# Message passing on a graph: where VectorE takes the places of a merge turn's eight tiles from

## The chip, the cores and the metric

The kernel runs on one core of one Trainium2 chip. The metric is the device time of one execution in microseconds (us), as the median of several runs.

## The reference

100,000 nodes with 32 features, 50,000 edges (src to dst, sorted by dst) with 32 features each. Two layers, each behind a layer norm and a relu:

```python
h = maximum(layernorm(x), 0)
e = concat(h[src], h[dst], edge_attr)
x = x + maximum(segment_max(relu(e @ W1 + b1) @ W2 + b2, dst), h)
h = maximum(layernorm(x), 0)
x = x + segment_sum(h[src], dst) / maximum(degree(dst), 1)
```

An empty segment's maximum is minus infinity, so such a node gets h. The change concerns the last line alone: how the sums over edges are added to the node rows that lie in SBUF.

## The kernel before

**Sizes.** Edges are taken in J = 49 groups of 1024, each of NB = 8 chunks of 128 edges, so C = 392 chunks. Nodes are taken in NT = 196 tiles of 512; a tile is TW = 128 columns of the SBUF tensor `nodes` ([128 partitions, 128 columns] f32).

**Merge steps.** As edges are sorted by dst, chunks and tiles are walked together, as in a merge: step s adds what chunk a(s) contributes to tile t(s), and a(s) + t(s) = s as long as neither has run out. There are M = 74 turns of eight steps, 592 in all; the last turn does four. For one step VectorE makes a one-hot matrix `pick` (128 x 512, bf16: which edge of the chunk belongs to which node of the tile), ScalarE copies the chunk's three bf16 parts into `step_rows` (L1092), TensorE makes twelve small matmuls (L1203) into PSUM, and VectorE adds the 128 x 128 result to the tile in `nodes`. A turn has two halves f of four steps, each with a PSUM bank of its own.

**The table.** In the prologue VectorE works a(s) and t(s) out as rows of f32 (`a_b`, `t_b`), and packs each turn's eight chunk numbers into one word of 32 bits in `steps`, [1, 74]: nine bits for the first, three bits each for how far the others are past it (L620 to L630). Later an engine's sequencer reads the word into a register (`step_word`, a load whose line in the profile is L304), shifts and masks a field out of it and adds it to the first (`chunk_of`), and VectorE's sequencer takes that from 8i + n and multiplies by 128 to have the tile's column (`tile_of`). ScalarE does the first part for itself, in `bring_rows`.

**Phases.** A prologue and a table phase (to about 280 us), a dense layer norm of all nodes, a second phase over the 49 groups (edge network and running maximum) and a third phase over the 49 groups (from about 1020 us). POOL gathers rows by indirect DMA throughout (L509), eight gathers a group: x by dst, augmented x by src, and in the third phase the running maxima by src into a ring of RING = 3 buffers `xs`. POOL may refill a buffer of the ring once VectorE has used it (`best_ready`).

**The third phase on VectorE** (`edge_values`, L910 to L938): for group j, layer norm of the group's rows, and between its steps a merge turn: `sum_turn(j - 1)` (L893), which reads the word of turn j - 2 and then, tile by tile, adds turn j - 2's result (`add_tile`, L868 to L873) and makes turn j - 1's pick (`picks`, L690 to L696). Ahead of each add VectorE waits until the add before it is complete (semaphore `added`), and ahead of each half's first for TensorE's `sum_ready`. Groups 0 to 11 and group 48 are written out, 12 to 47 are a loop whose body holds six. After group 48 comes `sum_turn(48)`, written out.

**The drain** (L955 to L967): turns 48 to 73 have no group to go with them. All is written out, and the order is written by hand: add of tile n, registers for the next chunk (`compute_val`, L964), pick of turn t + 1's tile n (L882), registers for the next place (`place_of`, `lower_ap`, L877), the wait, the next add (L891). At a turn's end comes the load of the next turn's word. TensorE starts half f of turn t + 1 when turn t's four adds of that half and turn t + 1's four picks are done and ScalarE has brought the rows; ScalarE starts on these when turn t's half is summed. SP stores finished tiles, two groups of four a turn, when `added` allows.

Code of VectorE's drain:

```python
for t in range(J - 1, M):
    for n in range(NB if t < M - 1 else HALF):
        add_at(t, n, place)
        if t == M - 1 and n == HALF - 1:
            break
        tn, nn = (t, n + 1) if n < NB - 1 else (t + 1, 0)
        word = step_word(dve, tn) if nn == 0 else word
        dve.compute_val(chunk_of(word, nn))
        if t + 1 < M - 1 or t + 1 < M and n < HALF:
            pick_at(t + 1, n)
        place = place_of(tn, nn, word)
```

Of the kernel before, what the change touches and what calls it, by code (L numbers as in the profile page):

```python
# [8 lines left out]
I32 = mybir.dt.int32  # L9
ALU = mybir.AluOpType  # L10
# [7 lines left out]
NB = 8  # L18
# [4 lines left out]
HALF = 4  # L23
# [4 lines left out]
def used(eng, signal, count):  # L28

    if not (isinstance(count, int) and count == 0):  # L30
        eng.wait_ge(signal, count)


def gnn_kernel(nc, x, src, dst, edge_attr, W1, b1, W2, b2, out):
# [10 lines left out]
    J = -(-E // GE)  # L45
# [4 lines left out]
    NT = -(-N // TILE)  # L50
    LASTP = (N - (NT - 1) * TILE) // H4
    TG = HALF
    M = -(-(C + NT - 1) // NB)
    STEPS = M * NB
# [7 lines left out]
    TW = H4 * D  # L62
# [16 lines left out]
    with ExitStack() as ctx:  # L79
        def sb(name, shape, dt=F32):  # L80
            return ctx.enter_context(nc.sbuf_tensor(name, shape, dt))

        def sem(name):
            return ctx.enter_context(nc.semaphore(name))

        def sems(name, n=SLOTS):
            return [sem(f"{name}{u}") for u in range(n)]


        nodes = sb("nodes", [P, (NT + HALF - 1) * TW])  # L90
        edges = sb("edges", [P, C * 3 * D // 2])
        node_of = sb("node_of", [P, TILE], F16)
        rel = sb("rel", [P, STEPS])
        rdeg = sb("rdeg", [P, C])
        idx = sb("idx", [P, C], I32)
        steps = sb("steps", [1, M], I32)
        pick = sb("pick", [P, 2, HALF, TILE], BF16)
        xs_mem = sb("xs", [P, RING * EW])
        scr = sb("scr", [P, 2816])
# [24 lines left out]
        a_b, t_b = (nodes[:, o + k * SB * P:o + k * SB * P + STEPS] for k in range(2))  # L124
# [12 lines left out]
        top = [C * D]  # L137
# [29 lines left out]
        at = tiny[:, 72:72 + 2 * SB].rearrange("p (w j) -> p w j", w=2)  # L167
# [97 lines left out]
        pick2_ready, sum_ready, added = sems("pick2_ready"), sems("sum_ready"), sem("added")  # L265
# [5 lines left out]
        def cols(v, at, n):  # L271
            return v[:, at:at + n] if isinstance(at, int) else v[:, bass.ds(at, n)]
# [28 lines left out]
        def step_word(eng, i):  # L301

            row = steps[0:1, i:i + 1] if isinstance(i, int) else steps[0:1, bass.ds(i, 1)]
            _, v = nc.values_load_multi_w_load_instructions(  # L304
                row, engines=(eng.engine,), min_val=0, max_val=(1 << FIELD + (NB - 1) * BITS) - 1,
                skip_runtime_bounds_check_because="the word was packed from these fields")
            return v[0]

        def more_of(word, n):
            return word >> (FIELD + (n - 1) * BITS) & ((1 << BITS) - 1) if n else 0  # L310

        def chunk_of(word, n):
            first = word & ((1 << FIELD) - 1)
            return (first + more_of(word, n) if n else first).with_bounds(min_val=0, max_val=C - 1)

        def tile_of(word, i, n, top=NT - 1):
            return (i * NB + n - chunk_of(word, n)).with_bounds(min_val=0, max_val=top)

        def pairs(eng, turn, turns=TURNS):
            turn(0, SLOTS)  # L320
# [233 lines left out]
        def _(dve):  # L554
            chain = [0]

            def link(ins):
                chain[0] += 1
                ins.then_inc(prep, 1)
                dve.wait_ge(prep, chain[0])  # L560
# [50 lines left out]
            for w, v in enumerate((a_b, t_b)):  # L611
                for ps, o, n in at_ps[w]:
                    n = min(n, STEPS - o)
# [14 lines left out]
            for n in range(1, NB):  # L628
                link(dve.tensor_tensor(step_bits[:, :, 0] if n < NB - 1 else steps[:, :],
                                       a_row[:, :, 0] if n == 1 else step_bits[:, :, 0], step_bits[:, :, n], ALU.bitwise_or))  # L630
            dve.sem_inc(table_ready, 1)

            link(dve.tensor_tensor(same_prev, dst_rows, prev_rows, ALU.is_equal))
            dve.tensor_scalar(penalty, same_prev, 1.0, BIG, ALU.subtract, ALU.mult)
            for q in range(4):
                v = same_prev[:, q * GE // 4:(q + 1) * GE // 4]
# [7 lines left out]
            one = one_ps[0:J, :].to_broadcast([J, GE])  # L644
# [47 lines left out]
            def picks(i, f, table, done, before_each=lambda q: None, more=True):  # L692
                for q in range(HALF):
                    before_each(q)
                    if more:
                        ins = dve.tensor_scalar(pick[:, f, q, :], node_of[:, :],  # L696
                                                cols(table, i * NB + (f * HALF + q), 1), None, ALU.is_equal)
                if more:
                    ins.then_inc(done[f], 1)
# [165 lines left out]
                dve.wait_ge(cand_out[u], 16 * (TURNS - u))  # L865
            dve.wait_ge(y_in, 16 * YEARLY)

            def add_tile(t, f, q, word):  # L868
                if q == 0:
                    dve.wait_ge(sum_ready[f], t + 1)  # L870
                used(dve, added, t * NB + (f * HALF + q))
                v = cols(nodes, tile_of(word, t, f * HALF + q, NT) * TW, TW)
                dve.tensor_tensor(v, v, sum_ps[f][:, q * TW:(q + 1) * TW], ALU.add).then_inc(added, 1)  # L873

            def place_of(t, n, word):
                v = cols(nodes, tile_of(word, t, n, NT) * TW, TW)
                dve.lower_ap(v)  # L877
                return v

            def pick_at(t, n):  # L880
                f, q = n // HALF, n % HALF
                ins = dve.tensor_scalar(pick[:, f, q, :], node_of[:, :], rel[:, t * NB + n:t * NB + n + 1], None, ALU.is_equal)  # L882
                if q == HALF - 1:
                    ins.then_inc(pick2_ready[f], 1)

            def add_at(t, n, v):
                f, q = n // HALF, n % HALF
                if q == 0:
                    dve.wait_ge(sum_ready[f], t + 1)
                dve.wait_ge(added, t * NB + n)  # L890
                dve.tensor_tensor(v, v, sum_ps[f][:, q * TW:(q + 1) * TW], ALU.add).then_inc(added, 1)  # L891

            def sum_turn(i, halves=2):  # L893
                word = None if isinstance(i, int) and i == 0 else step_word(dve, i - 1)
                for f in range(2):
                    if word is None:
                        picks(i, f, rel, pick2_ready)
                    else:
                        picks(i, f, rel, pick2_ready, lambda q: add_tile(i - 1, f, q, word), f < halves)
                    yield  # L900

            def third_part(j):
# [49 lines left out]
                pass  # L952
            for _ in sum_turn(J - 1):
                pass
            word = step_word(dve, J - 1)  # L955
            place = place_of(J - 1, 0, word)
            for t in range(J - 1, M):
                for n in range(NB if t < M - 1 else HALF):
                    add_at(t, n, place)
                    if t == M - 1 and n == HALF - 1:  # L960
                        break
                    tn, nn = (t, n + 1) if n < NB - 1 else (t + 1, 0)
                    word = step_word(dve, tn) if nn == 0 else word
                    dve.compute_val(chunk_of(word, nn))  # L964
                    if t + 1 < M - 1 or t + 1 < M and n < HALF:
                        pick_at(t + 1, n)
                    place = place_of(tn, nn, word)  # L967

        @block.scalar
        def _(act):  # L970
# [261 lines left out]
```

## Time and profile before

| | |
|---|---|
| median of three runs | 1651.43 us (1649.07 to 1651.75) |
| the profiled execution | 1652.12 us |
| its span, first to last instruction | 1650.3 us |
| VectorE busy | 1252.1 us, 3605 instructions |
| POOL busy | 1121.7 us, 1188 instructions |
| TensorE busy, mean granted clock | 712.0 us, 0.648 of full speed |

A row of a timeline is: start, duration, engine, line, operation, what it writes and reads. In brackets stands the engine's idle time before it and what ended it; "issue" is time in which it waited for nothing that the profile shows. A name with a q (DVEq) is the engine's sequencer: loads of registers, register arithmetic, waits. One such operation is not counted as busy time of the engine. An engine's duration is longer than its stride: the next instruction starts while the one before is still finishing.

### The profile page before, as it was taken

How to read it: one execution, taken by the hardware profiler on the slowest of the kernel's cores; microseconds unless marked ns; L12 is line 12 of the kernel's file. 1: busy time of each engine (PE TensorE's matmuls, PEld its weight loads, DVE VectorE, ACT ScalarE, POOL GpSimd, SP SyncE). 2: the span in 40 equal slices, each digit the busy share in tenths (PEclk: the TensorE clock that was granted, in tenths of full speed). 3: DMA queues.
4: the chain of work that ended last, by engine and by line, in shares of the span. 5: the costliest groups of instructions: out<-in, count | busy, mean ns of one | idle time of the engine just before them, and what ended most of it. 6: DMA issues, size and time to landing. Idle time of an engine off the chain costs nothing.

```text
span 1650.3 us, 34896 instructions
## 1 busy us (share of the span) xinstructions
PE 712.0 (43%) x8542; PEld 498.9 (30%) x8558; DVE 1252.1 (76%) x3605; ACT 399.6 (24%) x1228; POOL 1121.7 (68%) x1188
## 2 busy tenths in 40 slices
PE   4678875000044336556555664222222222322565
PEld 2323332000032224444444442122222222222565
DVE  8589998889973347776776774688777887887898
ACT  0000001553221112222222221233333333333443
POOL 7777777777777777777777773777777777775000
PEclk9999998555575556776777766555555555555555
DMA  4264001884243336666666666322222222221244
GB/s 54 55 174 124 14 14 34 212 208 128 48 80 66 65 68 118 118 121 110 121 125 111 122 114 121 85 55 57 53 52 52 52 52 52 52 52 39 64 126 122
DMA packets 467571, 143.87 MB, mean 87 GB/s; under 512 B 312537, under 2 KB 467259, under 8 KB 467504
## 3 DMA queue, kind: packets, MB, share of 16 engines
q1 hardware_dynamic: 395594, 109.59, 28.6%
q0 software_dynamic: 37632, 19.54, 9.1%
q10 hardware_dynamic: 34278, 14.16, 3.1%
q14 instruction: 63, 0.52, 0.1%
q8 instruction: 4, 0.07, 0.0%
HBM read 81.69 MB, written 61.48 MB: 87 GB/s over the span
## 4 chain that ended last, share of the span: by engine, by line
POOL 67%; issue 25%; DVEq 3%; DVE 3%; DMA 1%; PE 1%; ACT 0%; POOLq 0%; SPq 0%; ACTq 0%
POOL xs L509 23%; POOL edges L509 22%; POOL nodes L509 22%; DVEq L964 1%; DVEq L877 1%; DVE nodes L891 1%; DMA edges<-in_dst 1%; DVE pick L882 1%; PE bank L1182 1%; DVEq L304 0%; DMA nodes<-x_and_last_edge,idx 0%; DVE nodes L873 0%; PE bank L1186 0%; DMA xs<-running_max,idx 0%; DVEq L873 0%
## 5 line engine op out<-in xcount | busy, mean ns | idle before, releaser
L509 POOL DMA_INDIRECT xs<-running_max,idx x392 | 376.0, 959 | 141.6 <-issue 119.2
L509 POOL DMA_INDIRECT edges<-in_x,edges x392 | 373.3, 952 | 126.8 <-issue 124.1
L509 POOL DMA_INDIRECT nodes<-x_and_last_edge,idx x392 | 370.6, 945 | 124.6 <-issue 124.6
L1203 PE MATMUL bank<-step_rows,pick 128*128 128x32 bf16 x7056 | 211.8, 188 | 418.1 <-DVE pick L696 349.1
L1182 PE MATMUL bank<-nodes,scr 128*128 128x256 f32 x588 | 240.8, 592 | 316.3 <-DVE nodes L800 316.3
L1203 PEld LDWEIGHTS bank<-step_rows,pick 128*128 128x128 bf16 x7056 | 200.4, 104 | 429.8 <-ACT step_rows L1092 230.5
L1182 PEld LDWEIGHTS bank<-nodes,scr 128*128 128x128 f32 x588 | 175.1, 307 | 378.2 <-issue 192.0
L696 DVE TENSOR_SCALAR pick<-node_of,edges 128x512 bf16<-128x512 f16 x592 | 176.8, 363 | 15.5 <-PE bank L1154 7.4
L1154 PE MATMUL bank<-pick,edges 128*128 128x512 bf16 x576 | 150.3, 384 | 45.3 <-DVE pick L696 44.1
L1092 ACT ACTIVATE step_rows<-edges 128x96 bf16 x588 | 148.1, 283 | 73.7 <-PE bank L1203 60.6
L696 DVE TENSOR_SCALAR pick<-node_of,rel 128x512 bf16<-128x512 f16 x392 | 140.4, 359 | 0.0
L873 DVE TENSOR_TENSOR nodes<-nodes,bank 128x128 f32 x384 | 109.6, 285 | 37.4 <-issue 21.1
L778 DVE TENSOR_REDUCE bank<-nodes 128x8 f32 (+1 forms) x49 | 20.9, 427 | 131.1 <-DMA nodes<-x_and_last_edge,idx 131.0
L1186 PE MATMUL bank<-nodes,scr 128*128 128x256 f32 x196 | 64.4, 457 | 118.7 <-ACT nodes L1060 117.9
L1154 PEld LDWEIGHTS bank<-pick,edges 128*128 (+1 forms) x592 | 56.1, 97 | 138.0 <-issue 94.4
L1186 PEld LDWEIGHTS bank<-nodes,scr 128*128 128x128 f32 x196 | 37.6, 213 | 149.1 <-ACT nodes L1060 144.0
L1052 ACT ACTIVATE nodes<-nodes 128x8 int32 (+1 forms) x49 | 10.5, 214 | 288.2 <-DMA nodes<-x_and_last_edge,idx 288.2
L918 DVE TENSOR_TENSOR bank<-xs,scr 128x256 f32<-128x256 f32 x49 | 21.3, 435 | 68.8 <-DMA xs<-running_max,idx 55.0
L882 DVE TENSOR_SCALAR pick<-node_of,rel 128x512 bf16<-128x512 f16 x196 | 69.2, 353 | 4.3 <-issue 1.7
L996 ACT ACT_TABLE_LOAD x1 | 1.3, 1283 | 279.9 <-DVE bank L739 279.9
L1081 ACT ACTIVATE edges<-bank 128x256 f32 (+1 forms) x49 | 18.8, 383 | 176.1 <-DVE bank L938 176.1
L891 DVE TENSOR_TENSOR nodes<-nodes,bank 128x128 f32 x204 | 57.5, 282 | 3.1 <-issue 1.7
(147 smaller groups left out, 1098.0 us busy)
## 6 DMA issues: line engine op xcount, KB each, us to landing
x_h_gain_of_edge<-nodes SPq DMA_DIRECT2D x147, 128.0 KB, 3.1
scr<-x_h_gain_of_edge SPq DMA_DIRECT2D x49, 384.0 KB
x_and_last_edge<-scr ACTq DMA_DIRECT2D x48, 264.0 KB, 3.0
nodes<-segment_masks SPq DMA_DIRECT2D x98, 128.0 KB
nodes<-in_x SPq DMA_DIRECT2D x48, 256.0 KB
out<-nodes SPq DMA_DIRECT2D x48, 256.0 KB
x_plus_h<-nodes SPq DMA_DIRECT2D x35, 256.0 KB, 2.9
nodes<-x_plus_h SPq DMA_DIRECT2D x35, 256.0 KB, 5.8
```

Source lines behind the costliest of these rows:

```text
L509: pool.indirect_dma_start(rows(k), None, table, bass.IndirectOffsetOnAxis(ap=index[:, c:c + 1], axis=0)).then_inc(landed, 16)
L696: ins = dve.tensor_scalar(pick[:, f, q, :], node_of[:, :], cols(table, i * NB + (f * HALF + q), 1), None, ALU.is_equal)
L778: dve.tensor_reduce(both[:, 0], XS, AX_X, ALU.add)
L873: dve.tensor_tensor(v, v, sum_ps[f][:, q * TW:(q + 1) * TW], ALU.add).then_inc(added, 1)
L882: ins = dve.tensor_scalar(pick[:, f, q, :], node_of[:, :], rel[:, t * NB + n:t * NB + n + 1], None, ALU.is_equal)
L891: dve.tensor_tensor(v, v, sum_ps[f][:, q * TW:(q + 1) * TW], ALU.add).then_inc(added, 1)
L918: dve.tensor_tensor(best, rows2[r], pk[u][:, :, 1], ALU.max).then_inc(best_ready, 1)
L1092: ins = act.activation(step_rows[:, f, q, :], cols(parts, chunk_of(word, f * HALF + q) * (3 * D), 3 * D), ACT.Copy)
L1154: ins = pe.matmul(t_ps[b][:, :], cols(mark, i * NB + (n - b * P), P), pick[:, f, q, :], start=begin and n == 0, stop=end and n == NB - 1)
L1182: ins = pe.matmul(hid_ps[:, w * EW:(w + 1) * EW], w1_sb[:, o, w, :], v, start=o == 0, stop=o == 2)
L1186: ins = pe.matmul(msg_ps, w2_sb[:, w, :], hid[:, w * EW:(w + 1) * EW], start=w == 0, stop=w == 1)
L1203: ins = pe.matmul(sum_ps[f][:, (q * H4 + h) * D:(q * H4 + h + 1) * D], pick[:, f, q, h * P:(h + 1) * P], step_rows[:, f, q, w * D:(w + 1) ...
```

## The change

A new table `places`, [1, 592] int32, holds 128 t(s), the column of each step's tile. One more operation of VectorE in the prologue makes it. VectorE's merge turns read a turn's eight entries by `places_of`, one load of eight registers, and use them as they are; no shift, mask, addition, subtraction or product is left to the sequencer but that to an address in bytes. In the drain the load for turn t + 1 is no longer at the end of turn t but after its fourth add, ahead of the fourth pick, so that two sets of eight registers are alive there. `compute_val` is gone. ScalarE still reads the packed word, which stays.

```diff
+        places = sb("places", [1, STEPS], I32)
...
-        def tile_of(word, i, n, top=NT - 1):
-            return (i * NB + n - chunk_of(word, n)).with_bounds(min_val=0, max_val=top)
+        def places_of(eng, i):
+
+            row = places[0:1, i * NB:(i + 1) * NB] if isinstance(i, int) else places[0:1, bass.ds(i * NB, NB)]
+            _, v = nc.values_load_multi_w_load_instructions(
+                row, engines=(eng.engine,), min_val=0, max_val=(NT - 1) * TW,
+                skip_runtime_bounds_check_because="a tile is at most the last one")
+            return v
...
+            link(dve.tensor_scalar(places[:, :], t_b[0:1, :], float(TW), None, ALU.mult))
             dve.sem_inc(table_ready, 1)
...
-            def add_tile(t, f, q, word):
+            def add_tile(t, f, q, at):
...
-                v = cols(nodes, tile_of(word, t, f * HALF + q, NT) * TW, TW)
+                v = cols(nodes, at[f * HALF + q], TW)
...
-            def place_of(t, n, word):
-                v = cols(nodes, tile_of(word, t, n, NT) * TW, TW)
+            def place_of(at, n):
+                v = cols(nodes, at[n], TW)
                 dve.lower_ap(v)
...
-                word = None if isinstance(i, int) and i == 0 else step_word(dve, i - 1)
+                spots = None if isinstance(i, int) and i == 0 else places_of(dve, i - 1)
...
-            word = step_word(dve, J - 1)
-            place = place_of(J - 1, 0, word)
+            here = ahead = places_of(dve, J - 1)
+            place = place_of(here, 0)
             for t in range(J - 1, M):
                 for n in range(NB if t < M - 1 else HALF):
                     add_at(t, n, place)
                     if t == M - 1 and n == HALF - 1:
                         break
-                    tn, nn = (t, n + 1) if n < NB - 1 else (t + 1, 0)
-                    word = step_word(dve, tn) if nn == 0 else word
-                    dve.compute_val(chunk_of(word, nn))
+                    if n == HALF - 1 and t < M - 1:
+                        ahead = places_of(dve, t + 1)
+                    if n == NB - 1:
+                        here = ahead
                     if t + 1 < M - 1 or t + 1 < M and n < HALF:
                         pick_at(t + 1, n)
-                    place = place_of(tn, nn, word)
+                    place = place_of(here, (n + 1) % NB)
```

## Rows read from the trace of the kernel before

**Rows 1.** The page, part 5: name, count, busy us, mean ns, idle before.

```profile
L509 POOL DMA_INDIRECT xs<-running_max,idx x392 | 376.0, 959 | 141.6 <-issue 119.2
```

**Rows 2.** Groups of VectorE in the whole span: busy us, mean ns, idle us before.

```profile
L918 DVE TENSOR_TENSOR bank<-xs,scr 128x256 f32<-128x256 f32 x49 | 21.3, 435 | 68.8 <-DMA xs<-running_max,idx 55.0 <-issue 13.8
```

**Rows 3.** Timeline of VectorE at the last gather: start us, duration us.

```profile
1518.63 0.43 DVE L918 TENSOR_TENSOR bank<-xs,scr 128x256 f32<-128x256 f32 x1 [2.29 <-DMA xs<-running_max,idx]
```

**Rows 4.** Timeline of VectorE in the looped third phase: two adds and a pick.

```profile
1404.44 0.29 DVE L873 TENSOR_TENSOR nodes<-nodes,bank 128x128 f32 x1
1404.65 0.34 DVE L696 TENSOR_SCALAR pick<-node_of,rel 128x512 bf16<-128x512 f16 x1
1405.06 0.29 DVE L873 TENSOR_TENSOR nodes<-nodes,bank 128x128 f32 x1
```

**Rows 5.** Timeline of VectorE in the turn written out (group 48): two adds.

```profile
1521.72 0.29 DVE L873 TENSOR_TENSOR nodes<-nodes,bank 128x128 f32 x1 [0.21 <-issue]
...
1522.48 0.29 DVE L873 TENSOR_TENSOR nodes<-nodes,bank 128x128 f32 x1 [0.21 <-issue]
```

**Rows 6.** Groups of VectorE from 1550 to 1640 us: the drain.

```profile
L882 DVE TENSOR_SCALAR pick<-node_of,rel 128x512 bf16<-128x512 f16 x165 | 58.2, 353 | 3.5 <-issue 1.4
```

**Rows 7.** Timeline of VectorE in the drain, from one turn's end.

```profile
1566.42 0.28 DVE L891 TENSOR_TENSOR nodes<-nodes,bank 128x128 f32 x1
1566.82 0.35 DVE L882 TENSOR_SCALAR pick<-node_of,rel 128x512 bf16<-128x512 f16 x1
...
1568.36 0.35 DVE L882 TENSOR_SCALAR pick<-node_of,rel 128x512 bf16<-128x512 f16 x1
1568.63 0.28 DVE L891 TENSOR_TENSOR nodes<-nodes,bank 128x128 f32 x1
1568.85 0.35 DVE L882 TENSOR_SCALAR pick<-node_of,rel 128x512 bf16<-128x512 f16 x1
...
1571.06 0.35 DVE L882 TENSOR_SCALAR pick<-node_of,rel 128x512 bf16<-128x512 f16 x1
```

**Rows 8.** Line 877, place_of: the sequencer's operations, min/median/max ns.

```profile
L877 DVEq MOVE  x204: 36/36/36, 1536.1 to 1647.2; - x102
L877 DVEq FUSED_REGOPS  x204: 75/75/75, 1536.2 to 1647.3; - x102
```

**Rows 9.** Line 964, compute_val: the same columns.

```profile
L964 DVEq ALU_OP  x559: 45/45/53, 1536.4 to 1647.1; - x187
```

**Rows 10.** Line 304, the load of the packed word: min/median/max ns.

```profile
L304 ACTq TENSOR_LOAD <-steps x74: 273/279/483, 1045.7 to 1640.2; - x74
L304 DVEq TENSOR_LOAD <-steps x74: 299/304/555, 1053.9 to 1645.3; - x74
L304 ACTq FUSED_REGOPS  x47: 42/43/43, 1054.6 to 1520.9; - x47
L304 DVEq FUSED_REGOPS  x36: 53/53/65, 1154.7 to 1509.0; - x36
```

**Rows 11.** Timeline of VectorE in the drain: one of eleven such pauses.

```profile
1563.63 0.35 DVE L882 TENSOR_SCALAR pick<-node_of,rel 128x512 bf16<-128x512 f16 x1 [0.30 <-issue]
```

**Rows 12.** Timeline of all engines, the end.

```profile
1643.69 0.35 DVE L882 TENSOR_SCALAR pick<-node_of,rel 128x512 bf16<-128x512 f16 x1
1644.19 1.44 PE L1203 MATMUL bank<-step_rows,pick 128*128 128x32 bf16 x48 [0.94 <-DVE pick L882]
...
1646.02 0.29 DVE L891 TENSOR_TENSOR nodes<-nodes,bank 128x128 f32 x1 [0.41 <-PE bank L1203]
...
1647.38 0.29 DVE L891 TENSOR_TENSOR nodes<-nodes,bank 128x128 f32 x1 [0.16 <-DVE nodes L891]
```

**Rows 13.** Groups of VectorE in the whole span: an operation on 592 columns.

```profile
L617 DVE TENSOR_SCALAR nodes<-nodes,edges 49x592 f32<-49x592 f32 x8 | 3.8, 532 | 0.0
```

**Rows 14.** Line 372, SP's loop over the low 26 stores: first and last start.

```profile
L372 SPq FUSED_REGOPS  x26: 41/41/41, 150.2 to 384.3; - x26
```

**Rows 15.** Timeline of POOL: its first gather of the second phase.

```profile
413.81 0.94 POOL L509 DMA_INDIRECT nodes<-x_and_last_edge,idx  x1 [0.30 <-issue]
```

More of the change, by code:

```diff
@@ L893, in sum_turn @@
             def sum_turn(i, halves=2):
-                word = None if isinstance(i, int) and i == 0 else step_word(dve, i - 1)
+                spots = None if isinstance(i, int) and i == 0 else places_of(dve, i - 1)
                 for f in range(2):
-                    if word is None:
+                    if spots is None:
                         picks(i, f, rel, pick2_ready)
                     else:
-                        picks(i, f, rel, pick2_ready, lambda q: add_tile(i - 1, f, q, word), f < halves)
+                        picks(i, f, rel, pick2_ready, lambda q: add_tile(i - 1, f, q, spots), f < halves)
                     yield
```

## The prediction

> **What bounds the kernel now.** I read the page's costliest groups first, then the groups of VectorE, then its timeline in three places, then the operations of its sequencer, which are no busy time of the engine.
>
> In the third phase POOL's gathers set the pace: 392 gathers with 376.0 us of work and 119.2 us of issue between them, 1.26 us a gather, 10.1 us a group [rows 1]; the other 22.4 us of idle time lie ahead of the first. VectorE waits for them: 68.8 us ahead of the first operation of the 49 groups, 1.4 us each [rows 2]; as the very first waits for POOL's start, I count on 1.0 us a group. So until the last gather has landed, at 1518.6 us [rows 3], what VectorE saves is slack and no time, and it may lose about 1 us a group for nothing.
>
> From there to the end VectorE's own stream counts, and the question is whether the engine or its sequencer holds it. A tile is one add and one pick. In the loop two adds are 0.62 us apart, and a pick follows an add after 0.21 us, no earlier [rows 4]. In the turns written out at the end (group 48 and the turn after it, sixteen tiles) they are 0.76 us apart [rows 5]. In the drain it is 90 us for 165 tiles, 0.55 us each, or 4.36 us a turn [rows 6]. There the timeline shows a tile without extras: pick to add 0.27 us, add to pick 0.22 us, together 0.49; and a turn from pick to pick of 4.24 us [rows 7].
>
> **The sequencer's account.** A tile of the drain has one MOVE of 36 ns and one fused operation of 75 ns for the place [rows 8], and 559 arithmetic operations of 45 ns over 204 tiles for the chunk, 2.7 each [rows 9]. With three, the durations are 0.246 us. The stride of 0.49 leaves 0.244 us over seven instructions (these five, the add, the pick), 0.035 us each. That fills the stride: the sequencer bounds the drain. The engine's floor lies only a little lower, pick to add 0.27 and add to pick 0.21, 0.48 us.
>
> **Part 1, the arithmetic that goes.** Three arithmetic operations and the MOVE go; the fused one stays, as an address in bytes has to be made. The sequencer then needs 0.075 + 3 x 0.035 = 0.18 us a tile, and the engine's 0.48 us binds. In the drain 8 x 0.01 us a turn, and the 0.14 us of the halves' extra waits (4.24 less 8 x 0.49 less the load's 0.18) go into the slack: 0.22 us a turn. In the sixteen tiles written out, 16 x (0.76 - 0.48) = 4.5 us. In the loop 8 x 0.14 = 1.1 us a group, hidden by POOL.
>
> **Part 2, the load of eight registers.** This is the term that decides, and the trace has only loads of one register: 304 ns on VectorE, 279 ns on ScalarE [rows 10]. Today it opens a gap: add to pick 0.40 us at a turn's end [rows 7] against 0.22, 0.18 us a turn. The bounds for eight are one such load, 0.30 us, and eight times it, 2.43 us. What lies between can be judged from the two engines. The same fused operation takes 43 and 53 ns [rows 10], a ratio of 1.23, so arithmetic scales with the sequencer. If a part x of the load scales so and a part y doesn't, x + y = 279 and 1.23x + y = 304 give x = 108 and y = 171 ns on ScalarE. More than half of a load is thus a trip to memory whose time isn't the sequencer's. No row shows a sequencer with two things under way; each operation here is paid in full. So I take one trip a register: 0.30 + 7 x 0.171 = 1.50 us at least, and with a MOVE's 36 ns for each further register 1.75. I take **1.6 us**.
>
> The Trainium skill's page "Runtime: NRT & Kernel Launch", section "Instruction fetch mechanics", says that a register load costs about 200 ns per register, in bulk too. That speaks against this change; by it eight registers would be an estimated 0.30 + 7 x 0.2 = 1.70 us, and the total 1677 us. That is told of loads from HBM, and this table lies in SBUF.
>
> In the drain the load stands between the fourth add and the fourth pick. That pick now starts at load + about 0.08 us after the add instead of 0.21, so 1.6 us expose 1.47. A turn becomes 8 x 0.48 + 1.47 = 5.31 us, 1.07 more than 4.24; over 25 turns **+26.8 us**. The three loads ahead of the drain's first add (for group 48's turn, the next, and the drain's first) each cost 1.3 us more, of which some 0.2 lie beside VectorE's last instruction: +3.3 us.
>
> In the loop a load costs 1.3 us more and the arithmetic gives 1.1 back: 0.2 us against a slack of about 1.0, so nothing. This cover is gone at a load over 2.4 us.
>
> **Part 3, fewer instructions.** In the drain VectorE pauses for 0.3 to 0.4 us after about every 9.8 us, eleven times in 25 turns [rows 11]. A turn now has 8 x 7 instructions, the load and two waits, so a pause comes per some 130 instructions. If it goes by their number, 27 a turn make five pauses: 6 x 0.36 = -2.2 us. Bounds: 0 and -4.
>
> **Part 4, the end.** The last half turn takes 3.69 us from the last pick at 1643.69 to the last add at 1647.38; TensorE starts 0.50 us after the pick, works for 1.44, and the first of the last four adds comes at 1646.02, after registers [rows 12]. With those ready I put it at 2.1 us and the three others at 0.36 us each instead of 0.45: 3.2 us, -0.5 us.
>
> **Part 5, the prologue.** One more operation on 592 columns, by its neighbour 0.53 us [rows 13], and a link, 0.7 us at about 30 us. POOL gathers without a break and needs the dense phase's 26 low stores only for its second phase: their loop starts its last round at 384 us [rows 14], POOL its first gather at 413.8 us [rows 15]. Some 25 us hide 0.7. SP's and ScalarE's queues are unchanged; SP's stores only follow `added`.
>
> **Sum**, against the profiled execution's 1652.12 us: -4.5 + 3.3 + 26.8 - 2.2 - 0.5 = +22.9, so 1675.0; the median of the runs is 0.7 lower, which gives 1674.3, **1674 us**.
>
> **Rivals.** *Eight words come in one trip.* A load is then 0.30 us, exposes 0.17 us a turn, a turn is 4.01 us, and the sum is 25 x (-0.23) - 4.5 - 2.2 - 0.5 = -13.0: 1638.4 us. Each 0.1 us of load costs 28 x 0.1 = 2.8 us, so the point from which this mechanism decides is 0.30 + 13.0 / 28 = 0.77 us, 67 ns for each further register. For it: y is a trip, and 32 bytes lie together. Against it: nothing in the trace moves several words to registers at once. I give 0.34 to loads under 0.75 us (1636 to 1650), 0.06 to those about 0.77. The Trainium skill's "DMA: Bandwidth & Descriptors", section "Latency and other measured facts", gives such a load a floor of about 600 ns and says that the compiler unrolls fourfold to amortize it, which would be this rival; the 304 ns here are half that floor.
>
> *TensorE's loop becomes the bound*, within the rival above. From a half's last pick to that half's next add it takes 0.50 + 1.44 and a wake-up of at most 0.39 (1646.02 less 1645.63) [rows 12]: 1.94 to 2.33 us. VectorE's new way is 0.27 + 4 x 0.48 = 2.19. At 2.33 fifty halves lose 0.14, 7 us: 1645 instead of 1638. I give it 0.04 of the 0.34.
>
> *The eight registers come by eight loads.* Then 8 x 0.34 = 2.7 us; 1674 + 28 x 1.1 = 1705, and the loop's cover fails by 0.3 us a group over 36 groups: about 1715. Chance 0.05, within the slower.
>
> **Numbers.** Slower 0.60 (1.4 to 2.4 us of load, 1668 to 1698, or eight loads), same 0.06, faster 0.34. A change within 0.2%, 3.3 us, can't be told from none. The likeliest case's own range is 1668 to 1690. As both signs hold much, the range reaches from 1636, the rival's best, to 1688, a load of 2.1 us.
>
> **What would show it.** Right: on VectorE's sequencer a load of about 1.6 us once a turn; L964 gone and one fused operation a tile; in the drain 0.48 us a tile and once a turn some 1.7 us from an add to a pick; sixteen tiles before it at 0.48; POOL's gathers as before. Wrong: a load under 0.8 us, tiles at 0.49 still, or VectorE no longer waiting for the gathers in the loop.

## The result and the profile after

The changed kernel takes 1658.3 us in the median of six runs (1654.97 to 1662.64), the kernel before 1650.5 in as many (1649.07 to 1651.75): 1.0042 times as long, 95% interval 1.0031 to 1.0053. It is slower by 7.8 us, where 22.9 were forecast. The profiled execution of the kernel after took 1660.03 us, that of before 1652.12, a difference of 7.9 us.

What the sequencer does. The load is now line 320 and the place of a tile line 884; in the drain the pick is line 889 and the add line 898, in group 48's turn 703 and 880. The rows of one line, min/median/max in ns; the load first in the whole span (answering to [rows 10]), then in two parts of the drain, then line 884 (answering to [rows 8]):

```profile
L320 DVEq TENSOR_LOAD <-places x74: 593/600/1446, 1054.5 to 1650.0; - x74
```

```profile
L320 DVEq TENSOR_LOAD <-places x2: 597/598/598, 1535.1 to 1539.1; - x2
```

```profile
L320 DVEq TENSOR_LOAD <-places x23: 1422/1436/1446, 1543.1 to 1650.0; - x23
```

```profile
L884 DVEq FUSED_REGOPS  x204: 46/46/46, 1533.7 to 1654.3; - x102
```

The same instruction has two prices: about 0.60 us in 50 of the first 51 turns (the very first took 0.86), 1.44 us in the last 23, and nothing between in the drain. The change of price falls in the drain, at 1543 us. One fused operation is left per tile, of 46 ns and not 75.

The timeline of VectorE over one turn of the drain (answering to [rows 7]):

```profile
1572.35 0.28 DVE L898 TENSOR_TENSOR nodes<-nodes,bank 128x128 f32 x1
1573.70 0.35 DVE L889 TENSOR_SCALAR pick<-node_of,rel 128x512 bf16<-128x512 f16 x1 [1.07 <-issue]
1573.97 0.28 DVE L898 TENSOR_TENSOR nodes<-nodes,bank 128x128 f32 x1
1574.17 0.35 DVE L889 TENSOR_SCALAR pick<-node_of,rel 128x512 bf16<-128x512 f16 x1
1574.43 0.28 DVE L898 TENSOR_TENSOR nodes<-nodes,bank 128x128 f32 x1
...
1577.20 0.28 DVE L898 TENSOR_TENSOR nodes<-nodes,bank 128x128 f32 x1
```

A tile takes 0.46 us (0.26 from pick to add, 0.20 from add to pick), a turn 4.85 us from fourth add to fourth add, and 1.35 us of it lie between the fourth add and the pick that waits for the load. The first two turns of the drain, with the quick load, take 4.01 us.

Over longer stretches: the idle time ahead of a group's first operation, the group of the drain's picks from 1550 to 1640 us (answering to [rows 2] and [rows 6]), and the timeline at the last gather and in the turn written out (answering to [rows 3] and [rows 5]).

```profile
L925 DVE TENSOR_TENSOR bank<-xs,scr 128x256 f32<-128x256 f32 x49 | 21.4, 437 | 116.6 <-DMA xs<-running_max,idx 111.2 <-issue 5.4
```

```profile
L889 DVE TENSOR_SCALAR pick<-node_of,rel 128x512 bf16<-128x512 f16 x150 | 52.0, 347 | 19.3 <-issue 19.3
```

```profile
1519.87 0.43 DVE L925 TENSOR_TENSOR bank<-xs,scr 128x256 f32<-128x256 f32 x1 [3.02 <-DMA xs<-running_max,idx]
...
1522.30 0.29 DVE L880 TENSOR_TENSOR nodes<-nodes,bank 128x128 f32 x1 [0.20 <-issue]
1522.50 0.34 DVE L703 TENSOR_SCALAR pick<-node_of,rel 128x512 bf16<-128x512 f16 x1
1522.76 0.28 DVE L880 TENSOR_TENSOR nodes<-nodes,bank 128x128 f32 x1
```

VectorE waits longer for POOL's gathers than before (116.6 against 68.8 us), so what it saved in the loop is slack. The tiles written out are 0.46 us apart, were 0.76.

Where the time went, from four marks of the two traces (the start of group 48, the drain's first add, its last add, the end of the span):

| stretch | before | after | difference |
|---|---|---|---|
| to group 48 | 1518.63 | 1519.87 | +1.2 |
| group 48 and the turn after it | 17.74 | 14.00 | -3.7 |
| the drain, first to last add | 111.01 | 120.70 | +9.7 |
| the last stores | 2.92 | 3.67 | +0.7 |

The first line and the last are no more than what such stretches differ by from kernel to kernel: over the eleven traces of this study the last group begins between 1516.0 and 1521.8 us, and where SP's waits are untouched the last stores take 2.9 to 3.7 us.

### The profile page after: what moved, and what is told of

Its sections match the earlier page's. It is cut to its first block, busy times and chain, and to the rows that moved or that the text cites. A ratio compares the mean times of both kernels' runs of the same rounds, so it can differ in the third digit from the quotient of the medians.

```text
span 1658.2 us, 33249 instructions
## 1 busy us (share of the span) xinstructions
PE 712.2 (43%) x8558; PEld 497.6 (30%) x8558; DVE 1217.9 (73%) x3606; ACT 397.7 (24%) x1228; POOL 1122.5 (68%) x1188
## 4 chain that ended last, share of the span: by engine, by line
POOL 66%; issue 25%; DVE 5%; DMA 1%; PE 1%; DVEq 1%; ACT 0%; POOLq 0%; SPq 0%; ACTq 0%
POOL xs L515 23%; POOL edges L515 22%; POOL nodes L515 22%; DVE nodes L898 3%; DVE pick L889 1%; DMA edges<-in_dst 1%; PE bank L1190 1%; DVEq L320 0%; DMA nodes<-x_and_last_edge,idx 0%; DVE nodes L880 0%; PE bank L1194 0%; DMA xs<-running_max,idx 0%; DVEq L884 0%; ACT nodes L1068 0%; DMA running_max<-nodes 0%
## 5 line engine op out<-in xcount | busy, mean ns | idle before, releaser
L880 DVE TENSOR_TENSOR nodes<-nodes,bank 128x128 f32 x384 | 106.0, 276 | 12.8 <-issue 12.8
L785 DVE TENSOR_REDUCE bank<-nodes 128x8 f32 (+1 forms) x49 | 20.9, 427 | 122.6 <-DMA nodes<-x_and_last_edge,idx 122.4
L925 DVE TENSOR_TENSOR bank<-xs,scr 128x256 f32<-128x256 f32 x49 | 21.4, 437 | 116.6 <-DMA xs<-running_max,idx 111.2
L898 DVE TENSOR_TENSOR nodes<-nodes,bank 128x128 f32 x204 | 57.0, 279 | 1.3 <-PE bank L1211 0.5
```

The costliest lines, as they stand in the source:

```text
L785: dve.tensor_reduce(both[:, 0], XS, AX_X, ALU.add)
L925: dve.tensor_tensor(best, rows2[r], pk[u][:, :, 1], ALU.max).then_inc(best_ready, 1)
```

## The experiments

The cuts show the lines that matter. Left out are the head of `places_of`, which from "Two loads of four" on also takes an offset and a number of registers, and the load ahead of the drain's first add. Each run's times are compared with runs of the kernel before that were made beside it.

**Theory A** after this reading: a load of eight registers takes 0.60 us, and 1.44 us while SP's stores read SBUF; the change put the load where they do. **Theory B**: something that belongs to turn 51 and later, or to the place after the fourth add, makes the load slow.

The share of the DMA engines in three stretches of the kernel after (us; busy time of TensorE's matmuls, its weight loads, VectorE, ScalarE, POOL; granted clock of TensorE, DMA share, GB/s): during a slow load, before the first store, and during a quick load.

```profile
1543.10:1544.50 1.40, 0.40 (x15) 0.29 (x12) 0.44 (x2) 0.73 (x4) 0.00 (x0) 0.50 0.99 288
1541.00:1542.00 1.00, 0.63 (x26) 0.52 (x21) 1.00 (x6) 0.17 (x1) 0.00 (x0) 1.00 0.00 0
1539.10:1539.70 0.60, 0.45 (x17) 0.34 (x13) 0.44 (x2) 0.00 (x0) 0.00 (x0) 0.62 0.03 14
```

### The load back at the turn's end

```diff
-                    if n == HALF - 1 and t < M - 1:
-                        ahead = places_of(dve, t + 1)
                     if n == NB - 1:
-                        here = ahead
+                        here = places_of(dve, t + 1)
```

> The changed kernel with the drain's load put back to the turn's end. Theory A (stores): a load of eight registers takes 0.60 us while no store reads SBUF and 1.43 us while SP's stores do; the turn's end lies just ahead of the stores that it sets off. Then the drain's loads take 0.60 us, a turn is 8 x 0.46 + about 0.35 = 4.0 us instead of 4.84, and the time is 25 x 0.8 = 20 us under the changed kernel's, 1638 us, some 12 us under the kernel before. Theory B (place in the table or in the registers: the rows of turn 51 and later are slow for another reason): loads of 1.43 us from turn 51 on, 4.84 us a turn, 1658 us.

1642.3 us (1640.4 to 1645.1), 0.9946 of the kernel before (0.9934 to 0.9958). The loads of the drain, and the DMA engines during one of them and in the burst before it:

```profile
L320 DVEq TENSOR_LOAD <-places x23: 593/596/599, 1542.9 to 1631.3; - x23
```

```profile
1555.00:1555.60 0.60, 0.34 (x13) 0.23 (x9) 0.38 (x2) 0.07 (x1) 0.00 (x0) 0.50 0.00 0
1552.60:1554.40 1.80, 1.31 (x53) 1.24 (x50) 1.80 (x10) 0.67 (x4) 0.00 (x0) 1.00 0.97 284
```

All at 0.60 us, a turn 4.01. The table and the load of eight are a gain of 9 us; the load's place turns it into a loss: 16.0 us between this kernel and the changed one. Theory B falls for turns. By its packets the burst of a pair of stores lasts 2.0 us of a turn's 4.0. It begins 1.6 us after the load at the turn's end, so the load now falls outside it.

### The stores held back

```diff
+            sp.wait_ge(added, (M - 1) * NB + HALF)
             with sp.Fori(0, TURNS - 1) as i:
```

> The changed kernel, but SP holds all stores of the output back until the drain's last add. Theory A: all 26 loads of the drain at 0.60 us, the drain's turns at 4.01 us, as its first two are, and the last add some 19 us earlier than in the changed kernel; after it the stores take about 48 x 2 us by themselves, so the whole is slower. Theory B: loads stay at 1.43 us from turn 51 on.

One run, 1685.6 us. The load stands after the fourth add, as in the changed kernel:

```profile
L320 DVEq TENSOR_LOAD <-places x23: 593/597/599, 1544.3 to 1632.7; - x23
```

A turn is 4.01 us, the drain 101.4 us instead of 120.7 (19 us less, as expected). The stores then take 47 us by themselves, not the 96 that I expected.

### The stores four adds later

```diff
-                sp.wait_ge(added, i * NB + (J + 1) * NB)
+                sp.wait_ge(added, i * NB + (J + 1) * NB + HALF)
```

> The changed kernel as it is, with its load after the fourth add, but SP takes each pair of stores four adds later, so that they follow the load instead of meeting it. Theory A: loads of 0.60 us in all turns, 4.01 us a turn, about 1641 us (the last stores come no later than before). Theory B (something about the place after the fourth add): 1.43 us and 1658 us.

1641.8 us (1638.1 to 1644.1), 0.9924 of the kernel before (0.9904 to 0.9943).

```profile
L320 DVEq TENSOR_LOAD <-places x23: 594/597/599, 1545.1 to 1633.6; - x23
```

VectorE's code is that of the changed kernel, and its load is quick in every turn. By their packets the bursts now end 0.4 us before the load begins. With this and the stores held back, theory B has fallen for the place too: what counts is whether load and stores meet, and either can be moved.

### The old word loaded in the middle of the turn

```diff
-                    word = step_word(dve, tn) if nn == 0 else word
+                    if n == HALF - 1 and t < M - 1:
+                        ahead = step_word(dve, t + 1)
+                    word = ahead if nn == 0 else word
```

> The kernel before with its one-word load moved to where the change has its load of eight (after the fourth add), nothing else. Theory A as far as a single register goes: ScalarE's single loads of 0.28 us fall among the stores and show nothing, so 0.30 us here too and a time within 2 us of the kernel before. If each trip is lengthened by the stores, a load takes 0.4 us and the time is 2.5 us longer.

1658.3 us (1656.2 to 1662.0), 1.0046 of the kernel before (1.0029 to 1.0063). The first expectation missed, and the second too in size: the load of one register (min/median/max ns, between 1542 and 1634 us) takes 0.50 us instead of 0.30.

```profile
L304 DVEq TENSOR_LOAD <-steps x19: 484/502/830, 1545.3 to 1629.9; - x19
```

So a single register is hit as well. ScalarE's loads only seemed to show otherwise: in the drain of the kernel before they begin 2.0 us or more after a burst's first packet, when it is all but over, which I had not looked at. Moving the old load alone costs as much as the whole change.

### Two loads of four

```diff
                     if n == HALF - 1 and t < M - 1:
-                        ahead = places_of(dve, t + 1)
+                        here = [None] * HALF + list(places_of(dve, t, HALF, HALF))
                     if n == NB - 1:
-                        here = ahead
+                        here = places_of(dve, t + 1, 0, HALF)
```

> The changed kernel with two loads of four registers a turn in the drain: the next turn's first four at the turn's end, this turn's last four after the fourth add, among the stores. Theory A: 0.30 + 3 x 0.042 = 0.43 us at the turn's end, and 0.30 + 3 x 0.161 = 0.79 us after the fourth add from turn 50 on; a turn 3.68 + 0.16 + 0.52 = 4.36 us, 1646 us. Theory B: both slow or both quick in the same turns.

1643.3 us (1642.0 to 1646.5), 0.9958 of the kernel before (0.9942 to 0.9973). In one trace the loads alternate: 0.345 us at the turn's end, 0.62 to 0.66 after the fourth add, and a turn is 4.12 us (one load took 0.96). That is quicker than expected; four registers cost hardly more than one, in both places. The price isn't one per register.

### The price by size

The loads of a turn's eight registers are split into k and 8 - k, k going from 1 to 8, in one kernel at the turn's end, in one after the fourth add:

```diff
-                    if n == HALF - 1 and t < M - 1:
-                        ahead = places_of(dve, t + 1)
+                    if n == NB - 1 and t < M - 1:
+                        k = (t - J + 1) % NB + 1
+                        ahead = list(places_of(dve, t + 1, 0, k)) + (list(places_of(dve, t + 1, k, NB - k)) if k < NB else [])
```

> The price of a load by its size, outside the stores: at the turn's end turn 48 + m loads k = m mod 8 + 1 registers and then the other 8 - k. A price per register (theory of the prediction) would give a straight line through 0.304 (one), 0.345 (four) and 0.597 us (eight), which these three are not on: 0.014 a register to four, 0.063 beyond. So I expect a step: 1 to 4 registers 0.30 to 0.35 us, 5 to 8 about 0.55 to 0.60 us, where a second trip is made.

One run, 1665.4 us. At the turn's end, one row a load (ns three times, start): one register, the seven that follow it, two, three, four, five, six, seven, eight.

```profile
L320 DVEq TENSOR_LOAD <-places x1: 314/314/314, 1536.0 to 1536.0; - x1
L320 DVEq TENSOR_LOAD <-places x1: 1635/1635/1635, 1536.3 to 1536.3; - x1
L320 DVEq TENSOR_LOAD <-places x1: 538/538/538, 1541.4 to 1541.4; - x1
L320 DVEq TENSOR_LOAD <-places x1: 747/747/747, 1547.3 to 1547.3; - x1
L320 DVEq TENSOR_LOAD <-places x1: 355/355/355, 1553.2 to 1553.2; - x1
L320 DVEq TENSOR_LOAD <-places x1: 612/612/612, 1557.3 to 1557.3; - x1
L320 DVEq TENSOR_LOAD <-places x1: 834/834/834, 1562.1 to 1562.1; - x1
L320 DVEq TENSOR_LOAD <-places x1: 1032/1032/1032, 1567.0 to 1567.0; - x1
L320 DVEq TENSOR_LOAD <-places x1: 602/602/602, 1571.8 to 1571.8; - x1
```

My step after four is not what it is: two and three registers are dearer than four, and five to seven rise again to drop at eight. The rows fit reads of one register at about 0.22 us more each, where four registers side by side go in one read: 1, 2, 3 reads for one to three registers, 1 for four, 2, 3, 4 for five to seven, 2 for eight. The fours are counted from the load's own first register, and that must stand at a multiple of four in the table: seven registers from the second on hold the aligned fifth to eighth and still take 1.64 us, which is 0.31 + 6 x 0.22, seven reads. The kernel with the loads after the fourth add shows the same before its first store, with six from the third on in 1.41 us, six reads. Whether the address in SBUF or the number of the register has to be aligned, no run here separates.

> The same loads after the fourth add, among the stores. Measured so far there: one 0.50 (VectorE), four 0.64, eight 1.43 us. If each trip is lengthened alike, the step stands at the same sizes: 1 to 4 registers 0.5 to 0.65, 5 to 8 about 1.0 to 1.4 us; the second load of a pair may fall behind the stores and be quick.

One run, 1678.3 us. After the fourth add, all begun within the stores: one, two, three, four, five, six, seven and eight registers.

```profile
L320 DVEq TENSOR_LOAD <-places x1: 612/612/612, 1577.4 to 1577.4; - x1
L320 DVEq TENSOR_LOAD <-places x1: 1348/1348/1348, 1583.5 to 1583.5; - x1
L320 DVEq TENSOR_LOAD <-places x1: 1565/1565/1565, 1589.7 to 1589.7; - x1
L320 DVEq TENSOR_LOAD <-places x1: 661/661/661, 1595.9 to 1595.9; - x1
L320 DVEq TENSOR_LOAD <-places x1: 1382/1382/1382, 1600.7 to 1600.7; - x1
L320 DVEq TENSOR_LOAD <-places x1: 1652/1652/1652, 1561.3 to 1561.3; - x1
L320 DVEq TENSOR_LOAD <-places x1: 1858/1858/1858, 1566.9 to 1566.9; - x1
L320 DVEq TENSOR_LOAD <-places x1: 1436/1436/1436, 1572.5 to 1572.5; - x1
```

One and four registers are alike, and so are five and eight, as their numbers of reads are. But three and six, with three reads, and seven, with four, add only the quiet 0.2 us a read to that. The stores don't lengthen each read alike. What they do shows when a load's end is counted from the first packet of the burst, which the traces keep (us; the last packet of most bursts is done at 1.96):

| load | begins | takes | ends |
|---|---|---|---|
| 1 register | 0.24 | 0.61 | 0.85 |
| 1 (the old word, most turns) | 0.41 | 0.50 | 0.91 |
| 1 (the old word, five turns) | 0.75 | 0.83 | 1.58 |
| 4 (one read) | 0.25 | 0.66 | 0.91 |
| 4 (one load of the two fours) | 0.67 | 0.96 | 1.63 |
| 4, loaded second | 0.95 | 0.68 | 1.62 |
| 2 (two reads) | 0.25 | 1.35 | 1.60 |
| 5 | 0.24 | 1.38 | 1.62 |
| 8 | 0.25 | 1.44 | 1.69 |
| 3 (three reads) | 0.26 | 1.57 | 1.83 |
| 6 | 0.25 | 1.65 | 1.90 |
| 7 (four reads) | 0.25 | 1.86 | 2.11 |

A read that the burst catches ends about 0.9 us after the burst's start, or about 1.6 if it begins 0.67 us behind that start or later. From there on reads go at their quiet price, although the packets run for another 0.35 us. Two checks: the seven single reads begun at 0.89 take 2.03 us, to 2.92, which is 1.60 + 6 x 0.22; and in the kernel with the loads at the turn's end, nine second loads were under way when a burst began: seven of them end 0.91 or 0.92 us after its start, the others at 0.81 and 1.59. So the same load of one register costs 0.50 or 0.83 us by its moment alone. Here are two loads of the old word in the run that has it in the middle of the turn, and the DMA engines in a stretch ahead of each: the first load begins well after the stores did, the second soon after.

```profile
L304 DVEq TENSOR_LOAD <-steps x1: 828/828/828, 1564.0 to 1564.0; - x1
1563.25:1563.35 0.10, 0.10 (x11) 0.10 (x8) 0.10 (x1) 0.00 (x0) 0.00 (x0) 0.50 0.95 287
L304 DVEq TENSOR_LOAD <-steps x1: 501/501/501, 1568.7 to 1568.7; - x1
1568.20:1568.30 0.10, 0.10 (x11) 0.10 (x8) 0.10 (x2) 0.02 (x1) 0.00 (x0) 0.50 0.00 0
```

Why the ends fall at these two moments is open.

### The loads of four outside the stores

```diff
-                    if n == HALF - 1 and t < M - 1:
-                        ahead = places_of(dve, t + 1)
+                    if n == NB - 2 and t < M - 2:
+                        ahead = places_of(dve, t + 1, HALF, HALF)
                     if n == NB - 1:
-                        here = ahead
+                        here = list(places_of(dve, t + 1, 0, HALF)) + list(ahead)
...
-                spots = None if isinstance(i, int) and i == 0 else places_of(dve, i - 1)
                 for f in range(2):
+                    spots = None if isinstance(i, int) and i == 0 else (
+                        [None] * (f * HALF) + list(places_of(dve, i - 1, f * HALF, HALF)))
```

> Loads of four registers only, two a turn: in the drain after the seventh and after the eighth add, both outside the 1.8 us in which the stores read SBUF; in the third phase one ahead of each half. By theory A as measured so far (four registers 0.345 us outside, of which about 0.27 us lie beside the engine's work): a turn 3.68 + 2 x 0.08 = 3.84 us instead of 4.01 with one load of eight at the turn's end, 4 us less than that kernel, 1638 us. If the load after the seventh add still meets the end of the stores: 0.64 us, 4.1 us a turn, 1644 us.

1632.0 us (1631.1 to 1635.8), **0.9877 of the kernel before** (0.9860 to 0.9895), the fastest of this study. The two loads of a turn on VectorE's timeline, ahead of the first and the second pick here:

```profile
1559.69 0.28 DVE L898 TENSOR_TENSOR nodes<-nodes,bank 128x128 f32 x1
1559.96 0.35 DVE L889 TENSOR_SCALAR pick<-node_of,rel 128x512 bf16<-128x512 f16 x1
1560.23 0.28 DVE L898 TENSOR_TENSOR nodes<-nodes,bank 128x128 f32 x1
1560.51 0.35 DVE L889 TENSOR_SCALAR pick<-node_of,rel 128x512 bf16<-128x512 f16 x1
1560.78 0.28 DVE L898 TENSOR_TENSOR nodes<-nodes,bank 128x128 f32 x1
1560.97 0.35 DVE L889 TENSOR_SCALAR pick<-node_of,rel 128x512 bf16<-128x512 f16 x1
```

From add to pick it is 0.27 and 0.28 us at the loads, 0.19 elsewhere: almost all of a load lies beside the engine's work, and a turn is 3.84 us, as expected (the time is 6 us under the forecast). The first of the two begins while the burst's packets still have 0.24 us to run and takes 0.34 us all the same. The drain takes 97.1 us, 13.9 less than before; the stretch ahead of it 13.7, 4.0 less. The rest of the profiled 20 us is that POOL's last gather came 2.6 us earlier, which I don't put down to the edit. Against the kernel with the load at the turn's end the gain is 12 us more (20.9 and 8.9 in the medians), and only 4.3 of that lie in the drain and the stretch ahead of it; the rest lies mostly before group 48, and its cause is open.

### More instructions

This is an edit of the kernel just shown, not of the changed one:

```diff
+                    for _ in range(4):
+                        dve.sem_inc(pool_held, 1)
                     place = place_of(here, (n + 1) % NB)
```

> The kernel with loads of four at the turn's end, with four further sequencer instructions per tile of the drain (increments of a semaphore that nobody waits for): seven instructions a tile again, as in the kernel before, but VectorE's engine still the bound if four cost less than 0.28 us a tile. What it tells: whether the pauses of the kernel before come by the number of instructions alone. If so: packets of the instruction queue every 9 us or so, eleven in the drain instead of five, and eleven pauses, 25 turns at 3.84 us with 0.35 us more in eleven of them, 3 us longer than without. If a pause shows only where the sequencer has no slack: as many packets, but fewer pauses, and under 1 us longer.

1671.4 us, 1.0105 of the kernel before (1.0088 to 1.0121). This did not tell what it was for. Such an increment takes 0.093 us on the sequencer, not under 0.07, so the sequencer became the bound (0.53 us a tile outside the halves' ends):

```profile
1560.42 0.29 DVE L898 TENSOR_TENSOR nodes<-nodes,bank 128x128 f32 x1
...
1560.95 0.29 DVE L898 TENSOR_TENSOR nodes<-nodes,bank 128x128 f32 x1
```

Turns take 5.14 or 5.50 us, a pause of 0.35 us in about every second, as in the kernel before with its seven instructions a tile. That fits pauses which follow the number of instructions where the sequencer is the bound; whether slack hides them is open.

## Why the prediction was right and wrong

**The side came out right, by luck, and the size did not**: +22.9 us against +7.8. The step that failed is part 2, "one trip a register", with its 1.6 us for every load. The runs show two reads for eight aligned registers, 0.60 us, and 1.44 us only where they meet the stores. The side was luck because it rests on these stores, which the forecast did not have in it: with VectorE's code unchanged and the stores four adds later, the kernel is 11.1 us faster than before. Of the 15.1 us between forecast and result, 14.4 lie in the drain and its end, 2.5 in the stretch ahead of it, and 1.9 go the other way, before group 48 and in the last stores.

- *The load.* Forecast 1.6 us everywhere. Measured 0.60 us in the turns away from the stores, where eight aligned registers are two reads, and 1.44 us in the 23 turns where stores were under way. The forecast came near the second figure only by accident: it was worked out for reads without contention, one a register. That a read costs some 0.17 us beyond the sequencer's own work wasn't far off, as a further one is 0.22. What I had no row for is that four registers go in one, and I had not asked what the new place of the load meets. SP's queue was "unchanged", but the load was moved to the moment at which its stores run. The old place was quiet: the stores that a turn's end sets off begin 1.6 us after the load there.
- *The Trainium skill's price.* The Trainium skill's page "Runtime: NRT & Kernel Launch", section "Instruction fetch mechanics", has about 200 ns per register, in bulk too. For registers read singly the runs agree (0.22 us); for four aligned ones the measurement differs (0.04 us more than one) and decides. The floor of about 600 ns in the Trainium skill's "DMA: Bandwidth & Descriptors", section "Latency and other measured facts", was not seen either: 0.30 us for one.
- *The rival* "eight words come in one trip" was nearer to what a load does by itself, though two reads are not one. Its sum was -13.0 us at 0.30 us a load, and 2.8 us per 0.1 us more: with 0.60 us it gives -4.6. Measured with the load in the quiet place: -8.9 us.
- *A slip in the numbers.* By the forecast's own 2.8 us per 0.1 us, a load of 2.4 us makes 1696 us, not 1698. Nothing hangs on it.
- *Exposure in the drain.* +1.07 us a turn forecast; measured 4.84 - 4.24 = +0.60 in the turns with a slow load, and 4.01 - 4.24 = -0.23 in the first two. In the slow ones the difference is 0.16 us of load, 0.16 us because the pick comes at the load's duration less 0.08 us after the add, not plus 0.08 (the load starts 0.13 us ahead of that add, while the engine is still at the pick before), and 0.16 us because the tile's floor is 0.46 and not 0.48 us (8 x 0.02).
- *The arithmetic.* That the sequencer bounds the drain and the engine's floor lies just below was right, and so was that the sequencer stops being the bound in the written-out turns: 0.76 to 0.46 us a tile. With the three loads the stretch of group 48 came to -3.7 us, forecast -4.5 + 3.3 = -1.2.
- *Pauses.* Forecast eleven to five, -2.2 us. The turns of the kernel before show the eleven; those of the kernel after show one, of 0.27 us: some -3.6 us. The instruction queue still brings six packets in its drain, one about every 22 us (twelve before, every 9.8), but they cost nothing visible except once; why is open.
- *The end, the prologue, the loop.* From the last pick to the last add 3.09 us instead of 3.69, -0.6 for -0.5. The prologue's operation took 0.49 us and nothing followed from it. In the loop the load and the arithmetic were hidden by POOL; since the load is 0.60 us there, VectorE even gained slack.

## What to carry to other kernels

When a step is moved, ask not only what waits behind it but which transfers run at its new place: here a load to registers cost 0.6 us ahead of a pair of stores and 1.4 us beside them, and the place was worth 16 us where the edit's idea was worth 9. Load registers from SBUF in aligned fours, and keep such loads outside bursts of DMA. And when arithmetic is taken off a sequencer, read first how far below it the engine's own floor lies (here 0.46 under 0.49 us a tile in the drain, 0.46 under 0.76 in the written-out turns): that, and not the operations removed, is the gain.

## What the runs showed of the hardware

- A register load from SBUF to VectorE's sequencer takes 0.31 us for one register, 0.54 for two, 0.75 for three, 0.35 for four, 0.60 for eight. The cheap fours need a load that starts at a multiple of four.
- Beside a pair of stores that keep the DMA engines at 0.97 to 0.99 of their time, one register takes 0.48 to 0.83 us, four 0.61 to 0.96, eight 1.42 to 1.45. The reads that meet the burst end about 0.9 and 1.6 us after its first packet, and later ones cost no more than in quiet.
- POOL's gathers in the third phase, with a DMA share of 0.23, didn't lengthen the loads: 593 to 608 ns in 45 turns, after a first load of 856 ns. What loads and stores meet at (a port of SBUF, or its interconnect) no run here tells.
- An increment of a semaphore costs VectorE's sequencer 0.093 us, from the start of one to that of the next, although its row shows 21 ns.
